# A fused cross-attention and mixture-of-experts block: the dense stage in another order, three chunks of its head moved into attention batches

## The chip, the cores and the metric

One core of a Trainium2 chip. The metric is device time in microseconds of one execution of the program; the median of three runs is compared. A profile of one more execution gives the views shown here.

## The reference, cut to what matters

The block takes x (32 batches of 56 tokens, 128 features) and a context of 1500 keys per batch. `ln` has a gain and a shift, `plain_ln` has none.

```python
t = plain_ln(x)
# self-attention: the mask keeps the diagonal, so it is a linear map
t = ln1(t + (t @ wv + bv) @ wo + bo)
# cross-attention: 8 heads of 16 over 1500 keys
t = ln2(t + softmax(q(t) @ k(ctx) / 4) @ v(ctx) @ mha_out)
# dense: 128 -> 512 -> 128
t = ln3(t + relu(t @ lin1 + b1) @ lin2 + b2)
x = x + tanh(g_xattn) * t
h = plain_ln(x)
for l in range(4):                       # 4 layers of 4 experts, the best 2 weighted
    logits = h @ router[l] + rb[l]
    w = normalised_top2(softmax(logits))
    xe = plain_ln(h) * g[l, e] + b[l, e]                # per expert e
    h = sum_e w[e] * (h + gelu(xe @ w1[l, e] + b1) @ w2[l, e] + b2)
x = x + tanh(g_ffn) * h
```

## The kernel before, in words

All 1792 tokens stay on the chip. Features lie on partitions (`f_t`) or tokens do (`x_tm`, `y_tm`, `z_tm`; 16 tiles of 112 tokens). Five engines have hand-written streams, tied by semaphores; the order of each stream is the order of its calls in the source. Products run on TensorE (PE, `block.tensor`, L1128 on), with eight banks of PSUM for results. DVE is VectorE, ACT is ScalarE, POOL is GpSimd, SP issues loads.

**Attention** (`sequence(b, par)` on each engine, 32 batches). PE (L1353) forms scores of batch b in three thirds, and between them the maxima, values and keys of the batches after it, so that it has other work while ACT takes an exponential of a third (`probabilities`, L686). DVE reads the maxima (`maximum`, L845, twelve in six pairs), then finds the shift of the next batch (`shift`, L851), for which PE waits in `spread_shift` (L1197). ACT copies values (`value_copy`, L627) and keys; `copy_sums` (L694) takes the weighted result of a batch out of bank 4, and `weighted` (L1225) of the next batch waits for that copy (`o_copied`) before it writes the bank again. POOL splits the context in two halves (`t_high`, `t_low`), casts keys (`key_half`) and divides by the sums (`divide`, L445). Each bank has a role through attention: 0 to 3 scores, 4 the weighted values, 5 and 6 maxima, 7 (and 6) keys and values.

**The dense stage** works on four chunks (`CHUNKS`) of 8 batches, 448 tokens, in four tiles of 112. For one chunk:

- `project` (L1408, PE): two products of 448 columns; `to_residual` (L950, DVE) adds the result to `f_t`.
- `to_tokens` (L1149, PE): four transposes; `variances(LN_TWO)` (L807, DVE): statistics of each token; `scale` (L381, POOL): the power -1/2; `normalise` (L607, ACT): four activations.
- `to_features` (L1143, PE): four transposes back; `gained` (L616, ACT) applies the gain and the shift.
- first dense layer: four products of 448 columns (L1455), a ReLU on ACT behind each (L742); second layer: four products that add up in one bank (L1468); `to_residual` again (`dense_residual`, L1020).
- `to_tokens`, statistics, `scale(LN_THREE)` and `normalise(LN_THREE)`; then `outer_residual` (L958, DVE) adds to x and takes the statistics of the outer norm; `scale(LN_OUTER)` and `normalise(LN_OUTER)`.
- **routing**: `e_statistics` (L967, DVE), `normalise_e` (L509, POOL, some 18 small steps in a chain), `transposes_e` (L1421, PE), `split_xt` (ACT L720, DVE L975) into a high and a low half, `logits` (L1431, PE), `compare_experts` and `rank_experts` (DVE), `gaps` (POOL), `gate` (ACT, tanh), `weigh_experts` (POOL).

The statistics of routing (`e_stats_s`), its normalised tokens (`z_grp`) and the bank of its transposes exist once, so that routing m+1 waits for routing m at each of these places.

A loop over s (one on each engine: L563, L732, L1026, L1445) runs these steps as a pipeline, chunk s entering while chunk s-1 is in its dense layers. It starts when attention has ended. Routing of chunks 0 and 1 is in that loop, that of 2 and 3 in the first expert group.

**Expert groups** (`group(l, g)`): layer l, chunk g, experts e = 0 to 3. `hidden` (L1483, PE): twelve products of 448 columns; four Gelus and a cast on ACT (`unit`, L754); `low_parts` (L1051, DVE) forms the low half; `output` (L1499, PE) of the expert before; `accumulate` (L1056, DVE). Among these stands the routing of the chunk that the next layer needs, and POOL splits the weights of the next layer in eight pieces (`split_piece`, L450), two in each group. In group 0 of layer 0 PE also folds a bias (`fold_b1_rows`, `fold_b1_columns`), between which DVE copies the rows (`copy_b1`).

Of the kernel before, what the change touches and what calls it, by code (L numbers as in the profile page):

```python
# [31 lines left out]
def flamingo_block(nc, x, ctx_t, squares, columns, rows, dense, moe_columns, w1, w2, b2, out):  # L32
# [23 lines left out]
    with es:  # L56
# [89 lines left out]
        ffh = [region(c, HW).rearrange("p (q n) -> p q n", q=FT) for c in range(CHUNKS)]  # L146
# [23 lines left out]
        e_stds, lg_biases = sb("e_stds", [P, 2, CT]), sb("lg_biases", [P, 2, CT, EXPERTS])  # L170
# [33 lines left out]
        ff_back = sem("ff_back")  # L204
# [70 lines left out]
        def late(l, g):  # L275

            if is_int(g) and g < 2:
                if g == 0:
                    return follower(l - 1, CHUNKS - 1) if l else None
                return follower(l, 0)  # L280
            return follower(l, g - 1)
# [8 lines left out]
        def seq_pairs(engine, step):  # L290
# [7 lines left out]
            step(B - 1, 1)  # L298

# [52 lines left out]
        def _(pool):  # L352
# [126 lines left out]
            def sequence(b, par):  # L479
                if b < B - 2:  # L480
                    t_high(b + 2, par)
                    t_low(b + 2, par)
                    key_half(b + 2, par, 0)
# [79 lines left out]
            for s in range(CHUNKS + 1):  # L563
                if s >= 2:
                    scale(LN_OUTER, s - 2)
                if s < CHUNKS:
                    scale(LN_TWO, s)
                if s >= 1:
                    scale(LN_THREE, s - 1)
                if s == CHUNKS:  # L570
                    gaps(0)
                if s >= 2:
                    normalise_e(s - 2, 0, lambda i: y_tm[0:TP, CT * (s - 2) + i, :])
            weigh_experts(0, 0)
            scale(LN_OUTER, CHUNKS - 1)

            def group(l, g):
                f, r = follower(l, g), settled(l, g)
                if r is not None:
                    gaps(r[0])  # L580
                if f is not None:
                    if l == 0 and g == 0:
                        normalise_e(f[0], f[1], lambda i: y_tm[0:TP, CT * f[2] + i, :])
                    else:
                        normalise_e(f[0], f[1], lambda i: y_grp[0:TP, i, :])

                        TS(y_tm[0:TP, chunk(f[2]), :], y_grp[0:TP], ones32[0:TP, 0:1], 1.0, mul, mul).then_inc(y_saved, 1)
                if l < LAYERS - 1:
                    if g == 0:
                        split_ready(l + 1)  # L590
                    split_piece(l + 1, 2 * g)
                if r is not None:
                    weigh_experts(*r)
                if l < LAYERS - 1:
                    split_piece(l + 1, 2 * g + 1)
# [7 lines left out]
        def _(act):  # L603
# [96 lines left out]

            def sequence(b, par):
                probabilities(b, 0, par)
                if not is_int(b, 0):
                    copy_sums(b - 1)
                if not is_int(b, B - 1):
                    value_copy(b + 1, 1 - par, 0, 1)
                probabilities(b, 1, 1 - par)
                if not is_int(b, B - 1):
                    value_copy(b + 1, 1 - par, 1, GROUPS)
                keys = not (is_int(b) and b >= B - 2)  # L710
                if keys:
                    key_copy(b + 2, par, 0, 1)
                probabilities(b, 2, par)
                if keys:
                    key_copy(b + 2, par, 1, GROUPS)

            seq_pairs(act, sequence)
# [14 lines left out]
            for s in range(CHUNKS + 1):  # L732
                if s >= 1:
                    act.wait_ge(x2_tr, s)
                    gained(s - 1, 2, ln2_s, x2_tr_evac)
                if s >= 2:
                    normalise(LN_THREE, s - 2, bank_tiles(5), z_tm)
                if s >= 1:
                    for q in range(FT):
                        k = (s - 1) * FT + q  # L740
                        act.wait_ge(ff1_mm, k + 1)
                        nc.scalar.activation(ffh[s - 1][:, q, :], bank[3 + k % 2][:, 0:CW], ACT.Relu, bias=l1b_s[:, q:q + 1]).then_inc(ff1_act, 1)  # L742
                if s >= 3:
# [871 lines left out]
```

## Time and profile before

| | us |
|---|---|
| median of three runs | 914.74 (911.97 to 914.75) |
| the profiled execution | 913.32 |
| its span, first to last instruction | 910.9 |
| PE busy | 854.8 |
| DVE, ACT, POOL busy | 619.3, 583.4, 597.9 |

The span is cut into 40 slices, and the page gives each engine a digit of busy tenths for each. Views of the trace then list instructions in order of time, with their duration, and in square brackets how long the engine had been idle and who released it; others sum what ran in a stretch. Times are from the start of the span. A matmul of 32-bit numbers is recorded as two instructions.

### The profile page before, as it was taken

Reading aid. Unit: us, or ns where it says so; the run is one execution under the profiler, and the core shown is the slowest. Engines: PE = TensorE matmul, PEld = TensorE weight load, DVE = VectorE, ACT = ScalarE, POOL = GpSimd, SP = SyncE. Lnnn points to the kernel's source line nnn. Section 1 sums busy time; section 2 is a strip of 40 time slices with the busy share of each in tenths; the row PEclk is TensorE's granted clock in tenths of the full one; section 3 lists DMA queues with packets and bytes.
Section 4 is the critical chain, followed back from the end, with each engine's and each line's share of the span. In section 5 each row is a group of like instructions: output and inputs, shape, how many; then the busy total and the mean of one; then the engine's idle time right before and its main releaser. Section 6 shows DMA issues by size and latency. Waiting matters only on the chain.

```text
span 910.9 us, 36619 instructions
## 1 busy us (share of the span) xinstructions
PE 854.8 (94%) x16188; PEld 629.5 (69%) x16188; DVE 619.3 (68%) x1191; ACT 583.4 (64%) x787; POOL 597.9 (66%) x878
## 2 busy tenths in 40 slices
PE   4899999999999999999977868999999999999997
PEld 3567777777776777777753336877777777777876
DVE  6656666666666666666644656688778877887765
ACT  3656566666666666666644538777677767777774
POOL 6656675676566567566691557998878887886110
PEclk9999999999999999999999899999999999999999
DMA  8012112212211221221010000010101010000000
GB/s 295 34 37 70 62 46 71 71 37 71 71 49 60 71 69 39 71 71 37 4 58 38 1 1 1 1 48 0 48 1 48 0 47 2 2 0 2 12 11 20
DMA packets 10349, 38.33 MB, mean 42 GB/s; under 512 B 1112, under 2 KB 4824, under 8 KB 9184
## 3 DMA queue, kind: packets, MB, share of 16 engines
q1 hardware_dynamic: 9776, 35.39, 11.3%
q8 instruction: 119, 1.95, 0.8%
q10 hardware_dynamic: 432, 0.81, 0.3%
q14 instruction: 22, 0.18, 0.1%
HBM read 35.28 MB, written 0.92 MB: 40 GB/s over the span
## 4 chain that ended last, share of the span: by engine, by line
PE 80%; DVE 11%; ACT 4%; POOL 2%; issue 2%; DMA 1%; SPq 0%; DVEq 0%; ACTq 0%; POOLq 0%
PE psum L1131 69%; PE psum L1238 7%; DVE part_max L849 4%; PE psum L1215 3%; ACT q_region L766 1%; DVE stats L810 1%; DVE q_region L1054 1%; ACT q_region L771 1%; DMA x_tm<-in_x 1%; PE psum L1428 1%; DVE neg L856 1%; POOL ln_scale L385 1%; DVE neg_max L854 1%; ACT q_region L692 1%; DVE y_tm L1074 0%
## 5 line engine op out<-in xcount | busy, mean ns | idle before, releaser
L849 DVE TENSOR_REDUCE part_max<-psum 112x2 f32<-112x1000 f32 x192 | 230.5, 1201 | 132.0 <-PE psum L1131 132.0
L405 POOL TENSOR_TENSOR q_region<-q_region,ones 128x500 f16<-128x500 f32 x96 | 97.7, 1019 | 148.7 <-ACT q_region L625 148.7
L1054 DVE TENSOR_TENSOR q_region<-q_region 128x1792 f16<-128x1792 f32 x64 | 136.0, 2125 | 82.2 <-ACT q_region L771 82.1
L692 ACT ACTIVATE q_region<-psum 125x1792 f32<-125x1792 f32 x96 | 159.7, 1663 | 49.9 <-PE psum L1131 49.9
L766 ACT ACTIVATE q_region<-psum,b_fold 128x448 f32<-128x448 f32 x256 | 145.4, 632 | 70.0 <-PE psum L1131 68.6
L1131 PE MATMUL psum<-q_region 128*112 128x128 f16 (+2 forms) x1920 | 168.5, 246 | 0.0
L1131 PEld LDWEIGHTS psum<-q_region 128*112 128x112 f16 (+1 forms) x1920 | 128.3, 124 | 31.3 <-issue 0.8
L771 ACT CAST q_region<-q_region 128x1792 f16<-128x1792 f32 x64 | 107.9, 1686 | 2.0
L1131 PEld LDWEIGHTS psum<-q,q_region 32*125 32x125 f32 x3072 | 105.4, 184 | 0.5 <-issue 0.3
L1131 PE MATMUL psum<-q,q_region 32*125 32x112 f32 x3072 | 105.0, 268 | 0.1
L1238 PE MATMUL psum<-q_region 125*32 125x56 f32 x6144 | 102.2, 215 | 1.1 <-ACT q_region L692 0.8
L1238 PEld LDWEIGHTS psum<-q_region 125*32 125x32 f32 x6144 | 83.2, 110 | 25.6 <-issue 22.2
L625 ACT ACTIVATE q_region<-psum 128x500 f32<-128x500 f32 x96 | 56.6, 589 | 67.4 <-PE psum L1131 67.4
L399 POOL TENSOR_TENSOR t_lo<-t,t_hi 128x1500 f16<-128x1500 f32 x32 | 97.3, 3039 | 2.6
L1131 PE MATMUL psum<-w_hi,q_region 128*112 128x128 f16 x1024 | 96.3, 219 | 0.0
L1131 PEld LDWEIGHTS psum<-w_hi,q_region 128*112 128x112 f16 x1024 | 93.5, 130 | 1.0
L631 ACT ACTIVATE q_region<-psum 125x512 f32<-125x512 f32 x96 | 57.2, 596 | 55.5 <-PE psum L1131 55.5
L1131 PE MATMUL psum<-w_lo,q_region 128*112 128x128 f16 x512 | 92.4, 219 | 0.0
L1131 PE MATMUL psum<-q_region,q 32*112 32x500 f16 x384 | 77.2, 399 | 3.4 <-DVE part_max L849 2.3
L1131 PE MATMUL psum<-kv_hi,t_hi 128*125 128x128 f16 x384 | 79.4, 238 | 0.0
L1131 PE MATMUL psum<-kv_lo,t_hi 128*125 128x128 f16 x384 | 73.2, 222 | 0.0
L1131 PE MATMUL psum<-q_region,w_hi 128*128 128x448 f16 (+1 forms) x256 | 70.6, 358 | 2.7 <-ACT q_region L766 2.7
(179 smaller groups left out, 1650.5 us busy)
## 6 DMA issues: line engine op xcount, KB each, us to landing
t<-in_ctx_t SPq DMA_DIRECT2D x32, 750.0 KB, 4.3
w_raw<-in_w SPq DMA_DIRECT2D x8, 1024.0 KB, 4.8
x_tm<-in_x SPq DMA_DIRECT2D x4, 224.0 KB, 7.0
out<-x_tm SPq DMA_DIRECT2D x4, 224.0 KB, 2.5
squares_s<-in_squares ACTq DMA_DIRECT2D x1, 576.0 KB, 5.1
dense_s<-in_dense SPq DMA_DIRECT2D x1, 512.0 KB, 11.6
rows_s<-in_rows ACTq DMA_DIRECT2D x1, 201.0 KB, 7.5
b_raw<-in_b SPq DMA_DIRECT2D x8, 2.0 KB
```

The lines of the kernel that those rows point to most:

```text
L399: T(t_lo[par][:, :], t32[par][:, :], t_hi[par][:, :], sub).then_inc(t_split, 1)
L405: T(k16[par][:, keys], k32[par][:, keys], ones32[:, 0:1].to_broadcast([P, KW]), mul).then_inc(k16_done, 1)
L625: nc.scalar.activation(k32[par][:, r * KW:(r + 1) * KW], bank[K_BANKS[r]][:, 0:KW], ACT.Copy, scale=1.0 / WS).then_inc(k_done, 1)
L631: nc.scalar.activation(v_own[par][0:KP, GT * g:GT * (g + 1), :, 0:HD], bank[V_BANKS[g]][0:KP, :].rearrange("p (t h w) -> p t h w", t=GT, h ...
L692: nc.scalar.activation(probs[ring][0:KP, :, :], psum[0:KP, 0:STRIPS, 0:QW], ACT.Exp).then_inc(prob_done, 1)
L766: nc.scalar.activation(h32[par][:, q, :], bank[q][:, 0:CW], ACT.Gelu, scale=1.0 / WS, bias=b1_fold[l % 2][:, k:k + 1]).then_inc(gelu_done, 1)
L771: nc.scalar.copy(h_hi[par], h32[par]).then_inc(hhi_done, 1)
L849: V.tensor_reduce(out=part_max[0:PAIR, st:st + 2, r], in_=psum[0:PAIR, 5:7, 0:KW], axis=AX.X, op=ALU.max).then_inc(max_read, 1)
L1054: V.tensor_tensor(h_lo[par], h32[par], h_hi[par], sub).then_inc(hlo_done, 1)
L1131: return nc.tensor.matmul(dst, lhs, rhs, start=start, stop=stop)
L1215: nc.tensor.matmul(bank[st][0:KP, 0:QW].rearrange("p (t n) -> p t n", t=GT), scale_h[rows, 0:KP], shift16[par][rows, None, :].to_broadcast ...
L1238: last = nc.tensor.matmul(bank[4][st * SR:(st + 1) * SR, half * NQ:(half + 1) * NQ], v_own[par][0:KP, t, 2 * st + half, :], probs[ring][0: ...
```

## The change

In attention, on batch b with `c, part = asked(b)`, that is for chunk c in the batches 8c + 9 to 8c + 12: part 0 projects chunk c into bank 4 and adds the residual; part 1 turns it to tokens in bank 4, which ACT copies out, and DVE takes the statistics, POOL the scale; in part 2 ACT normalises; in part 3 PE turns it back and ACT applies the gain. That is done for chunks 0 to 2. The first three dense products of chunk 0 go into the last batch. The loop over s is gone: each engine has a written order for what is left (chunk 3's head, the dense layers of all chunks, routing of chunk 0). Routing of chunks 1 to 3 goes into groups 0 and 1 of layer 0. The pieces of layer 1's weights go 3, 3 and 2 into groups 1 to 3. The first two `output_bias` come ahead of the last sums on DVE. ACT's loop over batches is written out. Router terms have four slots instead of two. `late` no longer returns a routing for group 1 of layer 0.

```diff
-        ffh = [region(c, HW).rearrange("p (q n) -> p q n", q=FT) for c in range(CHUNKS)]
+        ffh = [region(c, HW).rearrange("p (q n) -> p q n", q=FT) for c in (1, 0, 2, 3)]
...
-            slot = m % 2
+            slot = m % 4
...
+        def asked(b):
+            c, part = divmod(b - (CB + 1), CB)
+            return (c, part) if 0 <= c < CHUNKS - 1 else (None, None)
+        ASK_BANK, LAST_BANK = 4, 7
+        def dense_bank(c, q):
+            return q % 2 if c else (5, 6, 7, 0)[q]
+        def dense_back(c):
+            return 4 + c % 2
```

POOL, in a batch, behind t_low:

```diff
+                    if part == 1:
+                        scale(LN_TWO, c)
```

POOL, in place of the loop over s:

```diff
+            scale(LN_THREE, 0)
+            scale(LN_TWO, CHUNKS - 1)
+            scale(LN_OUTER, 0)
+            scale(LN_THREE, 1)
+            first_routing(0)
+            scale(LN_OUTER, 1)
+            scale(LN_THREE, 2)
+            first_routing(1)
+            gaps(0)
+            scale(LN_THREE, 3)
             weigh_experts(0, 0)
-            scale(LN_OUTER, CHUNKS - 1)
+            scale(LN_OUTER, 2)
+            scale(LN_OUTER, 3)
+            first_routing(2)
+            gaps(1)
+            weigh_experts(1, 1)
+            first_routing(3)
```

POOL, groups of layer 0 (none in group 0):

```diff
+                if l == 0 and g == 1:
+                    cuts = 0, 1, 3
+                elif l == 0:
+                    cuts = (3, 4, 6) if g == 2 else (6, 7, 8)
```

ACT, in a batch:

```diff
                 probabilities(b, 0, par)
                 copy_sums(b - 1)
+                if part == 1:
+                    tokens_copy(c, ASK_BANK)
+                if part == 3:
+                    second_gained(c, ASK_BANK)
                 value_copy(b + 1, 1 - par, 0, 1)
                 probabilities(b, 1, 1 - par)
                 value_copy(b + 1, 1 - par, 1, 2)
+                    if part == 2:
+                        second_norm(c)
                 value_copy(b + 1, 1 - par, 2, 3)
```

ACT, group 0 and group 1 of layer 0, behind unit e:

```diff
+                        if e == 0:
+                            gate(0)
+                            third_norm(CHUNKS - 1)
+                        if e == 1:
+                            split_xt(1, 1)
+                            outer_norm(2)
+                        if e == 2:
+                            outer_norm(CHUNKS - 1)
+                        if e == 3:
+                            gate(1)
+                            split_xt(2, 2)
+                    if second:
+                        if e == 1:
+                            split_xt(CHUNKS - 1, CHUNKS - 1)
+                        if e == 3:
+                            gate(2)
```

DVE, in a batch:

```diff
                     maximum(b + 1, j)
+                    if j == 1:
+                        if part == 0:
+                            asked_residual(c, ASK_BANK)
+                        if part == 1:
+                            tile_statistics(c)
+                    if part == 1 and j == 3:
+                        token_variances(LN_TWO, c)
```

DVE, in place of the loop over s:

```diff
+            dense_residual(0)
+            third_variances(0)
+            asked_residual(CHUNKS - 1, LAST_BANK)
+            tile_statistics(CHUNKS - 1)
+            token_variances(LN_TWO, CHUNKS - 1)
+            outer_residual(0)
+            dense_residual(1)
+            third_variances(1)
+            output_bias(2)
+            routing_statistics(0)
+            outer_residual(1)
+            output_bias(3)
+            dense_residual(2)
+            third_variances(2)
+            split_xt(0, 0)
+            routing_statistics(1)
+            dense_residual(3)
+            compare_experts(0)
+            rank_experts(0)
+            third_variances(3)
+            outer_residual(2)
```

DVE, groups 0 (start) and 1 (second) of layer 0:

```diff
+                    if start and e == 2:
+                        compare_experts(1)
+                        rank_experts(1)
+                    if second and e == 1:
+                        compare_experts(2)
+                        rank_experts(2)
...
                     low_parts(l, g, e)
                     if start and e == 0:
                         outer_residual(CHUNKS - 1)
+                    if start and e == 1:
+                        split_xt(1, 1)
...
                             e_statistics(f[0], lambda i: y_grp[0:TP, i, :])
+                        if second:
+                            split_xt(2, 2)
...
+                    if start and e == 1:
+                        routing_statistics(2)
+                    if start and e == 3:
+                        routing_statistics(CHUNKS - 1)
```

PE, in a batch, behind the second maxima:

```diff
+                    if part == 0:
+                        pe.wait_ge(o_copied, b)
+                        project(c, ASK_BANK)
+                    if part == 1:
+                        pe.wait_ge(o_copied, b)
+                        asked_tokens(c, ASK_BANK)
+                    if part == 3:
+                        pe.wait_ge(o_copied, b)
+                        asked_features(c, ASK_BANK)
```

PE, in place of the loop over s:

```diff
+            dense_rows(0, 3)
+            dense_out(0)
+            dense_rows(1, 0)
+            dense_rows(1, 1)
+            dense_tokens(0)
+            dense_rows(1, 2)
+            project(CHUNKS - 1, LAST_BANK)
+            dense_rows(1, 3)
+            asked_tokens(CHUNKS - 1, LAST_BANK)
+            dense_rows(2, 0)
+            dense_out(1)
+            dense_rows(2, 1)
+            dense_tokens(1)
+            dense_rows(2, 2)
+            asked_features(CHUNKS - 1, LAST_BANK)
+            dense_rows(2, 3)
+            dense_rows(3, 0)
+            dense_rows(3, 1)
+            dense_out(2)
+            dense_rows(3, 2)
+            dense_rows(3, 3)
+            transposes_e(0, 0)
+            dense_tokens(2)
+            dense_out(3)
+            logits(0, 0, 0)
+            dense_tokens(3)
```

PE, groups 0 (start) and 1 (second) of layer 0:

```diff
                     hidden(l, g, e)
                     if start and e == 1:
+                        transposes_e(1, 1)
+                    if second and e == 1:
+                        logits(2, 0, 2)
+                    if second and e == 3:
+                        logits(CHUNKS - 1, 0, CHUNKS - 1)
...
                     if start and e == 2:
+                        logits(1, 0, 1)
...
+                    if start and e == 3:
+                        transposes_e(2, 2)
+                    if second and e == 1:
+                        transposes_e(CHUNKS - 1, CHUNKS - 1)
```

In the last batch PE has `dense_rows(0, 0)` to `dense_rows(0, 2)` behind the weighted products, and ACT the ReLUs `dense_hidden(0, 0)` to `dense_hidden(0, 2)`. `dense_rows`, `dense_out` and `dense_tokens` are the first layer (one product), the second layer and the turn to tokens, `third_variances` and `third_norm` the statistics and the normalisation of the third norm, `asked_tokens` and `asked_features` those of the second norm; each waits for its input and for its bank.

## Rows read from the trace of the kernel before

**Rows 1.** The page: busy time of the engines, and PE in 40 slices of the span.

```profile
PE 854.8 (94%) x16188; PEld 629.5 (69%) x16188; DVE 619.3 (68%) x1191; ACT 583.4 (64%) x787; POOL 597.9 (66%) x878
...
PE   4899999999999999999977868999999999999997
```

**Rows 2.** Windows: attention batch, dense stage, group 1: us, busy by engine, granted clock, DMA.

```profile
170.30:183.67 13.37, 13.30 (x362) 9.64 (x361) 8.78 (x12) 8.36 (x10) 8.53 (x10) 1.00 0.18 61
475.69:560.85 85.16, 62.11 (x269) 32.08 (x269) 49.06 (x193) 41.57 (x86) 41.77 (x94) 0.90 0.04 13
560.85:591.98 31.13, 31.13 (x405) 25.53 (x406) 20.96 (x48) 24.21 (x33) 28.22 (x54) 1.00 0.01 2
```

**Rows 3.** Waits of PE: attention (20 to 455), expert groups (560 to 900).

```profile
PE psum L1131 <- DVE part_max L849: 2.1, 2, 1.3
...
PE psum L1131 <- DVE b_fold L869: 1.8, 3, 0.7
```

**Rows 4.** Timeline of PE in the dense stage: start, us, instructions (idle before, releaser).

```profile
475.62 1.77 PE L1131 MATMUL psum<-qo,squares_s 128*128 128x448 f32 x4
...
494.67 0.65 PE L1153 MATMUL psum<-ident,f_t 128*112 128x128 f32 x4
495.16 0.55 PE L1146 MATMUL psum<-ident,z_tm 112*128 112x112 f32 x4
495.54 0.93 PE L1131 MATMUL psum<-qo,squares_s 128*128 128x448 f32 x2
...
504.64 3.27 PE L1131 MATMUL psum<-q_region,dense_s 128*128 128x448 f32 x8
```

**Rows 5.** Timeline of one attention batch: PE's second maxima, ACT's copy of bank 4.

```profile
186.58 0.42 PE L1131 MATMUL psum<-q_region,q 32*112 32x500 f16 x2
...
186.75 0.24 ACT L699 COPY o_raw<-psum 128x112 f32<-128x112 f32 x1
```

**Rows 6.** Timeline of PE in the last attention batch: one of three such waits.

```profile
467.45 0.41 PE L1215 MATMUL psum<-shift,scale_h 32*125 32x448 f16 x4 [0.86 <-ACT q_region L692]
```

**Rows 7.** Timeline of DVE and ACT in the dense stage.

```profile
477.43 0.69 DVE L952 SCALAR_TENSOR_TENSOR f_t<-psum,columns_s,f_t 128x448 f32<-128x448 f32 x1 [0.23 <-PE psum L1131]
...
478.86 0.89 DVE L810 BATCH_NORM_STATS2 stats<-psum 112x6 f32<-112x128 f32 x4 [0.74 <-PE psum L1153]
...
500.08 0.69 DVE L962 TENSOR_TENSOR z_tm<-z_tm,rows_s 112x512 f32<-112x512 f32 x1 [0.92 <-ACT z_tm L612]
...
502.93 0.16 DVE L817 TENSOR_SCALAR ln_var<-mv 112x4 f32<-112x4 f32 x1
...
482.04 1.50 ACT L612 ACTIVATE z_tm<-psum,ln_shift,ln_scale 112x128 f32<-112x128 f32 x4 [6.05 <-POOL ln_shift L386]
```

**Rows 8.** Timeline of PE: a long wait, first expert matmul, first output of an expert.

```profile
500.62 3.29 PE L1131 MATMUL psum<-f_t,dense_s 128*128 128x448 f32 x4 [2.33 <-ACT q_region L742]
...
542.14 0.54 PE L1131 MATMUL psum<-q_region,w_hi 128*128 128x448 f16 x2
...
553.70 0.23 PE L1131 MATMUL psum<-b_parts,ones_w 128*112 128x128 f16 x1 [0.90 <-DVE q_region L1054]
```

**Rows 9.** Timeline of POOL: a routing's first, fifth and last step; one beside DVE's split.

```profile
545.92 0.20 POOL L516 TENSOR_TENSOR m_sum<-e_stats_s 112x4 f32<-112x4 f32 x1
...
546.72 0.22 POOL L520 TENSOR_SCALAR e_neg<-m_sum 112x4 f32<-112x4 f32 x1
...
549.94 1.74 POOL L534 TENSOR_SCALAR z_grp<-y_tm,e_scale,e_shift 112x128 f32<-112x128 f32 x4
...
580.14 2.02 DVE L1054 TENSOR_TENSOR q_region<-q_region 128x1792 f16<-128x1792 f32 x1 [0.43 <-ACT q_region L771]
...
580.23 2.02 POOL L520 TENSOR_SCALAR e_neg<-m_sum 112x4 f32<-112x4 f32 x1
```

**Rows 10.** Timeline of ACT: the table load and a later gate.

```profile
546.23 1.28 ACT L766 ACT_TABLE_LOAD   x1
...
580.02 0.20 ACT L727 ACTIVATE gap<-gap 112x4 f32<-112x4 f32 x1
```

More of the change, by code:

```diff
@@ L275, in late @@
         def late(l, g):
[L277 to L280, printed above, removed]
+            if l == 0 and g < 2:
+                return None
+            if is_int(g, 0):
+                return follower(l - 1, CHUNKS - 1)
             return follower(l, g - 1)
@@ L561, in _ @@
             pool.wait_ge(w_loaded, 16)
[L563 to L573, printed above, removed]
-            weigh_experts(0, 0)
@@ L577, in group, with pieces @@
+            scale(LN_OUTER, 3)
[3 more added lines that the diff above has]
+            first_routing(3)
+            def pieces(l, k0, k1):
+                for k in range(k0, k1):
+                    split_piece(l + 1, k)
             def group(l, g):
                 f, r = follower(l, g), settled(l, g)
-                if r is not None:
+                if l == 0 and g == 0:
+                    return
+                if l == 0 and g == 1:
+                    cuts = 0, 1, 3
+                elif l == 0:
+                    cuts = (3, 4, 6) if g == 2 else (6, 7, 8)
+                else:
+                    cuts = 2 * g, 2 * g + 1, 2 * g + 2
+                first = l == 0 and g == 1
+                if r is not None and not first:
@@ L580, in group @@
                     gaps(r[0])
                 if f is not None:
[L582 to L587, printed above, removed]
+                    normalise_e(f[0], f[1], lambda i: y_grp[0:TP, i, :])
@@ L588, in group @@
+                    TS(y_tm[0:TP, chunk(f[2]), :], y_grp[0:TP], ones32[0:TP, 0:1], 1.0, mul, mul).then_inc(y_saved, 1)
+                if first:
+                    gaps(r[0])
                 if l < LAYERS - 1:
-                    if g == 0:
+                    if g == (0 if l else 1):
                         split_ready(l + 1)
-                    split_piece(l + 1, 2 * g)
+                    pieces(l, cuts[0], cuts[1])
                 if r is not None:
@@ L774, in group @@
                 f = follower(l, g)
-                start = l == 0 and is_int(g, 0)
+                start, second = l == 0 and g == 0, l == 0 and g == 1
                 r = settled(l, g)
@@ L1085, in group @@
                 f = follower(l, g)
-                start = l == 0 and is_int(g, 0)
+                start, second = l == 0 and g == 0, l == 0 and g == 1
                 p = late(l, g)
@@ L1097, in group @@
                     if start and e == 1:
-                        split_xt(CHUNKS - 2, CHUNKS - 2)
+                        split_xt(1, 1)
+                    if second and e == 2:
+                        split_xt(CHUNKS - 1, CHUNKS - 1)
                     if e:
@@ L1383, in sequence @@
                 weighted(b, par, 0, par, 2, 4)
+                if not more:
+                    dense_rows(0, 1)
                 if more:
@@ L1395, in sequence @@
                 weighted(b, par, 1, 1 - par)
+                if not more:
+                    dense_rows(0, 2)
                 if keys:
@@ L1519, in group @@
                 f = follower(l, g)
-                start = l == 0 and is_int(g, 0)
+                start, second = l == 0 and is_int(g, 0), l == 0 and is_int(g, 1)
                 p = late(l, g)
```

267 lines of the change are left out of this document (143 added, 124 removed).

## The prediction, made before the changed kernel ran

> **What bounds the kernel now.** I read the page first: TensorE (PE) is busy 94% of the 910.9 us span, and after the first slices the only dip in its line lies in slices 21 to 25 [rows 1]. The windows then price the stages. An attention batch takes 13.37 us with PE busy 13.30; there DVE, ACT and POOL are each free for over 4.5 us. From late in expert group 0 to the end of group 1 PE is busy 31.13 of 31.13 us. The stretch between, 85.16 us, has PE busy 62.11 and a mean granted clock of 0.90 [rows 2]. The waits agree: in attention PE's largest named wait sums to 2.1 us over two cases, and in the expert stage to 1.8 us over three [rows 3]. So on both sides of the dense stage, PE work added is time added; inside it 23 us are idle and some 8 more are lost to half clock, and only these can be won. PE's work is the same before and after, apart from how it overlaps: the change earns what idle time it fills, less what new waits it makes.
>
> **The sum** is made against the profiled execution, 913.32 us (span 910.9), which lies 1.4 us under the median 914.74. The measurement of this kernel tells about 0.3%, 2.7 us, from no change.
>
> **Attention, nine batches.** Chunks 0 to 2 move projection, tokens and features into batches 9 to 12, 17 to 20 and 25 to 28 (one of each four, part 2, gives PE nothing). On PE: two 448-column matmuls, 1.77 us as shown; four transposes to tokens, start to next start 0.49; four to features, 0.38 [rows 4]. That is 2.6 us a chunk by spacing, 3.0 by durations. Each of the three PE pieces first waits for bank 4 to be copied: PE reaches the place at 187.0 us in the batch shown, and ACT's copy ends at 186.99 [rows 5], so I take 0.15 us each and no less than nothing. PE's second wait, ahead of the next product into bank 4, comes two score blocks later; the residual (0.69 us on DVE [rows 7]) is long done. Of what moves to the others: DVE gets 0.69 us in part 0 and a variance of 1.6 in part 1, ACT a copy, a normalisation of 1.5 or a gain, POOL two small steps; queued behind them are the maxima (DVE), the value copies and exponentials (ACT), the key casts (POOL). The 4.5 us free cover all, except that the variance ends beside the fifth maximum and holds the shift, for which PE waits: 0.25 us. Sum per chunk 2.6 to 3.0 + 0.45 + 0.25, so **+10 us**. Ends: 7.3 (spacing alone, less what small waits absorb) and 15 (the waits grow to 1 us each where DVE or ACT is late).
>
> **The last batch.** Three of chunk 0's first-layer matmuls (0.78 each: eight records of the second layer, four such matmuls, take 3.27 [rows 4]) sit where PE waited 0.86 for an exponential; such waits stand at 467.45, 470.51 and 474.13 [rows 6]. They cost nothing; if the exponential came earlier, 0.78 each.
>
> **The dense stage.** Before, the end of the last weighted product (475.69) to the first expert matmul (542.14 [rows 8]) is 66.4 us. I lay the new order on PE, 0 at 475.69, with 0.78 per first-layer matmul, 3.12 per second layer, 0.5 per transposition, and a handover at each wait. First-layer matmul 3 and the ReLU behind it end at 1.6; second layer 0 ends at 4.7; two of chunk 1, tokens 0, one more, projection 3 and the last of chunk 1 at 9.9; tokens 3 at 10.6; one of chunk 2 at 11.3; second layer 1 at 14.4; one more at 15.2. Here DVE is late: its queue has chunk 3's statistics and the whole outer residual of chunk 0 (500.08 to 503.09, 3.0 us [rows 7]) ahead of the residual that tokens 1 needs, so PE waits until 18.3. A wait of 2.33 us before was followed by matmuls at half clock (1.2 of 2.4 GHz), 3.29 us for two where 1.56 is the rule [rows 8]: 1.7 lost, which I take once here. Then tokens 1 to the first-layer end of chunk 2 at 22.5, two of chunk 3 at 24.1, second layer 2 at 27.2, two more at 28.8. The next wait is POOL's routing of chunk 0: it can start only at 23.7, after DVE's statistics, and takes 6.6 (5.76 by the rows below and some blocked steps), so PE goes on at 30.5. Transposes, tokens 2, second layer 3, logits and tokens 3 end at 36.1. **66.4 becomes 36: -30.4.** Ends: -36 (none but the first wait) and -24 (two further waits of 3 us).
>
> **Expert groups 0 and 1.** From the first expert matmul to 591.98 (the end of group 1 on PE, by the window [rows 2]) is 49.8 us before. After, the first output needs 8.0 us from the first hidden layer (11.6 before, 542.14 to 553.70 [rows 8], as its Gelu waited for a gate): 3.6 won. But everything of routing 1 to 3 is now queued on POOL in a line: routing 1, gaps, third scale, weights, two outer scales, routing 2, gaps, weights, routing 3. A routing alone takes 5.76 us (545.92 to 551.68); beside DVE's split of a hidden layer a 0.22 us step took 2.02, as long as the split [rows 9]. I take 5.8 + 2 for the later ones. Chunk 3's third norm waits behind routing 1 and gaps on POOL, and DVE takes its outer residual (3.0) before it copies the folded biases that PE turns next: PE stands 5.0 us there (46.9 to 51.9 on the same clock) and 4.8 are lost, **+1.2** up to group 1. Then comes the step that I think decides: in group 1 DVE takes group 0's statistics before it splits chunk 2, and these wait until POOL has normalised chunk 3, since the statistics buffer is single. Routing 3 starts when DVE has chunk 3's statistics, at about 68.9 on the same clock, and ends at 76.6; DVE then needs 1.6, so logits 2 start at 78.2. PE stands before them from 73.0, after group 1's second hidden layer: **a wait of 5.3 us**, followed by half clock for 1.6. Extra PE work in the two groups (transposes and logits moved in) is 1.1. Sum 1.2 + 5.3 + 1.6 + 1.1, **+9.2 us**. Ends: +1 (routing unhindered and started earlier) and +14 (it takes the 9 us that two such collisions make).
>
> Left at nothing: ACT's loop written out (ACT is 4.5 us free per batch), output_bias in DVE's idle last batch, the router's four slots, ffh's other region (no copy), and weight pieces at 3, 3, 2 a group (POOL resumes in phase after the stall; without it, about 2 us in group 2).
>
> Tanh runs after Gelu at 580.02 with no table load beside it; the one load in the expert stage, 1.28 us at 546.23, is the change to Gelu [rows 10]. So gate 0, moved behind Gelus, costs its 0.2 us. 
>
> **Rivals.** (1) *No stall in group 1*: routing 3 is there in time. For it: the late steps can shift by a few us, and a pure routing is 5.76. Against: three routings share one queue. Then the last part is +2, the time **895**. (2) *The dense stage stays a chain of handovers*: DVE's fixed order, not PE, sets the pace, with waits like that before tokens 1 at each chunk. For it: a variance to its normalisation takes 478.86 to 482.04, 3.2 us, plus 1.5 on ACT [rows 7]. Against: four chunks' matmuls lie between. It then shortens by 24 instead of 30, **908.5**. (3) *Slower*: the bank-4 handover. Each inserted piece has PE wait for ACT and DVE in an otherwise gapless batch; if a piece exposes the residual's handover (0.69 us + 0.1) and puts the maxima late by the 1.3 us that PE's longest wait on them was [rows 3], that is 2.1 more for each of nine, +19 instead of a few tenths: **921**. It decides from 1.2 us more per piece (11.2 / 9). Against: the free time per batch. (4) The change not doing what it says: the mapping of batches gives three chunks, so I give this nothing; *no measurable change* is left to a sum of misses.
>
> **Chances.** Forecast 0.62, rival 1 0.17, rival 2 0.13, rival 3 0.05, no change 0.03. The unknowns (-3/+5, -6/+6, -8/+5) seldom fall the same way: together about 8. The range 893 to 910 takes in the forecast, rival 2 and nearly all of rival 1. Faster 0.92 (the first three), same 0.03, slower 0.05.
>
> **What would show it.** Batches 9, 10 and 12 longer by 1.9, 0.9 and 0.6 us, batch 11 as before at 13.37, and so for the other two chunks; the first expert matmul some 30 us closer to the last weighted product; POOL's last routing with DVE's statistics waiting on it, and PE idle for 5 us before logits 2. Wrong would be: nine batches longer by over 2 us each; PE idle in most gaps between dense matmuls; or no wait in group 1.

## The result, and the profile after

The changed kernel takes **899.86 us** (median of four, 898.13 to 903.2); the kernel before, on the same chip, 914.14 (911.97 to 914.75). The ratio is 0.985, interval 0.982 to 0.988. The forecast was 902.0, range 893 to 910. The profiled execution took 900.55 us with a span of 898.8, against 913.32 and 910.9.

The span falls by 12.1 us. Laid out along the marks that both traces have:

| stretch, us | before | forecast | after |
|---|---|---|---|
| start to DVE's first `neg_max` | 47.8 | as before | 48.7 |
| to its last `neg_max` (31 batches) | 415.1 | 425.1 | 422.7 |
| to the end of the last weighted product | 12.8 | as before | 11.6 |
| to the first expert matmul | 66.4 | 36.1 | 35.4 |
| to the end of group 1 | 49.8 | 59.0 | 61.1 |
| rest | 318.9 | as before | 319.2 |

The page of the changed kernel, engines and PE's slices, against [rows 1]:

```profile
PE 852.6 (95%) x16188; PEld 630.9 (70%) x16188; DVE 620.0 (69%) x1191; ACT 585.1 (65%) x791; POOL 598.6 (67%) x878
...
PE   4899999999999999999999877999999999999997
```

The work is the same; the dip in PE's line is now three slices instead of five. PE's idle time, span less busy, falls from 56.1 to 46.2 us, which is 9.9 of the 12.1; its busy time falls by 2.2. The windows price it. Columns: stretch, length, busy time of PE, PEld, DVE, ACT, POOL (instructions), granted clock, DMA share, GB/s. After, the four batches that carry chunk 0's head, then the dense stage, then groups 0 and 1:

```profile
169.97:184.93 14.96, 14.90 (x367) 10.40 (x365) 9.45 (x13) 8.36 (x11) 8.51 (x10) 1.00 0.17 55
184.93:198.85 13.92, 13.83 (x367) 10.08 (x365) 10.15 (x23) 8.86 (x12) 9.75 (x12) 1.00 0.17 59
198.85:212.21 13.36, 13.30 (x363) 9.64 (x361) 8.77 (x12) 9.77 (x15) 8.51 (x10) 1.00 0.20 61
212.21:226.02 13.81, 13.75 (x367) 10.04 (x365) 8.78 (x13) 8.98 (x12) 8.53 (x10) 1.00 0.18 60
483.09:518.51 35.42, 30.16 (x109) 15.56 (x103) 22.18 (x92) 18.73 (x42) 19.27 (x43) 0.95 0.08 30
518.51:579.65 61.14, 50.54 (x531) 38.53 (x529) 39.94 (x117) 39.78 (x60) 45.47 (x100) 0.89 0.01 1
```

and the last two stretches in the kernel before:

```profile
475.69:542.14 66.45, 47.76 (x162) 23.82 (x162) 36.44 (x150) 28.84 (x63) 27.82 (x59) 0.90 0.05 17
542.14:591.98 49.84, 45.47 (x516) 33.79 (x515) 33.58 (x91) 36.95 (x54) 42.17 (x89) 0.97 0.01 1
```

Read length minus busy PE. In the batches it stays at 0.06 to 0.09 us, as before (0.07 [rows 2]): what a batch grows by is PE work alone, no wait. The batches of chunks 1 and 2 grow as these do, to within 0.02 us. In the dense stage PE's idle time falls from 18.7 to 5.3, which is 13.4 of the 31.0; of the busy time that left the stage, 7.7 us went with the three heads into attention and some 2.3 (3 of 0.78) with three first-layer matmuls into the last batch. In groups 0 and 1 it rises from 4.4 to 10.6, and PE's busy time by 5.1 for 1.1 us of work moved in: the rest is half clock, 0.89 granted against 0.97.

The waits behind the 5.3 and the 10.6, from the timeline of PE after the change (idle before and releaser in brackets):

```profile
484.83 3.27 PE L1269 MATMUL psum<-q_region,dense_s 128*128 128x448 f32 x8 [0.72 <-ACT q_region L758]
...
500.74 0.65 PE L1291 MATMUL psum<-ident,f_t 128*112 128x128 f32 x4 [2.50 <-DVE f_t L1025]
...
511.88 0.60 PE L1624 MATMUL psum<-ident,z_grp 112*128 112x112 f32 x4 [0.70 <-POOL z_grp L552]
...
513.59 0.65 PE L1291 MATMUL psum<-ident,f_t 128*112 128x128 f32 x4 [1.11 <-DVE f_t L1025]
...
526.80 0.23 PE L1269 MATMUL psum<-b_parts,ones_w 128*112 128x128 f16 x1 [2.10 <-DVE q_region L1181]
...
533.19 1.87 PE L1269 MATMUL psum<-ident,b_rows 128*128 128x4 f32 x8 [3.31 <-DVE b_rows L953]
...
561.08 0.25 PE L1269 MATMUL psum<-rw_hi,q_region 128*112 128x4 f16 x1 [4.90 <-DVE q_region L1107]
```

At 500.74 PE stands before tokens 1, for a residual that DVE runs behind the outer residual of chunk 0. At 533.19 it stands for the bias rows, which DVE copies behind the outer residual of chunk 3. At 561.08 it stands before logits 2, for the split of chunk 2. The chain behind that last wait, in the timelines of POOL and of DVE after the change:

```profile
553.53 2.00 POOL L541 TENSOR_TENSOR lg_biases<-e_mean,rw_sum 112x16 f32<-112x16 f32 x1
...
557.79 1.74 POOL L552 TENSOR_SCALAR z_grp<-y_tm,e_scale,e_shift 112x128 f32<-112x128 f32 x4
```

```profile
559.63 0.87 DVE L1102 BATCH_NORM_STATS2 e_stats_s<-y_grp 112x6 f32<-112x128 f32 x4 [3.14 <-POOL z_grp L552]
560.42 0.61 DVE L1107 TENSOR_TENSOR q_region<-psum,q_region 128x448 f16<-128x448 f32 x1
```

DVE has idled 3.14 us for POOL to finish routing 3 (559.53), takes group 0's statistics, and only then the split, which ends at 561.03; PE goes on 0.05 us later. All waits here are those of one profile; a second one of the same kernel, below, has others in the dense stage.

### The profile page after: what moved, and what is told of

It reads as the page before. It is cut to its first block and busy times, and to the rows that moved or that the text cites. A ratio compares the mean times of both kernels' runs of the same rounds, so it can differ in the third digit from the quotient of the medians.

```text
span 898.8 us, 36427 instructions
## 1 busy us (share of the span) xinstructions
PE 852.6 (95%) x16188; PEld 630.9 (70%) x16188; DVE 620.0 (69%) x1191; ACT 585.1 (65%) x791; POOL 598.6 (67%) x878
## 5 line engine op out<-in xcount | busy, mean ns | idle before, releaser
L1269 PE MATMUL psum<-w_hi,q_region 128*112 128x128 f16 x1024 | 98.5, 221 | 0.0
L1269 PEld LDWEIGHTS psum<-w_hi,q_region 128*112 128x112 f16 x1024 | 95.7, 132 | 0.9
L1269 PE MATMUL psum<-kv_hi,t_lo 128*125 128x128 f16 x384 | 72.7, 222 | 0.0
```

The source lines that it names most:

```text
L1269: return nc.tensor.matmul(dst, lhs, rhs, start=start, stop=stop)
```

## The experiments

The theory to test: each step that waits in a fixed queue costs its wait on PE and a stretch of half clock behind it. The main rival: these waits are symptoms, and to remove one moves it along the chain. All variants change the changed kernel, which is called *the change* here. Its own time, in two sessions of four runs each, is 899.86 and 900.06. The first four variants were timed beside the kernel before, but not beside the change. The stretches and waits given are those of one profile each.

**Split of chunk 2 ahead of group 0's statistics** (DVE, group 1).

```diff
                     if start and e == 1:
                         split_xt(1, 1)
+                    if second and e == 0:
+                        split_xt(2, 2)
...
                             e_statistics(f[0], lambda i: y_grp[0:TP, i, :])
-                        if second:
-                            split_xt(2, 2)
```

> DVE's split of chunk 2 in expert group 1 goes ahead of group 0's statistics; nothing else moves. Theory A (the 4.9 us wait of PE before logits 2 is made by DVE's order: the split, ready long before, sits behind statistics that wait for POOL's routing 3): the wait before logits 2 falls below 0.5 us, the half clock behind it goes with it, and the span falls by 4 to 7.4 us, less a wait of up to 2 us at the next output of an expert. Theory B (POOL's routing 3 holds PE in any case, through the transposes of chunk 3 or the outputs): the wait moves by one or two steps and the span falls by under 1.5 us.

896.05 us (ratio 0.979, 0.977 to 0.982; kernel before, beside it, 914.76). The waits of PE from 484 to 600 us:

```profile
PE psum L1269 <- DVE q_region L1181: 4.9, 4, 2.1
PE psum L1291 <- DVE f_t L1025: 2.7, 2, 2.5
PE psum L1624 <- POOL z_grp L552: 2.5, 1, 2.5
PE psum L1269 <- DVE b_rows L953: 2.1, 1, 2.1
```

The 4.9 us for the split (L1107) are gone, and the same two groups take

```profile
520.92:576.37 55.45, 49.49 (x531) 37.62 (x529) 39.53 (x117) 39.42 (x59) 41.92 (x92) 0.91 0.01 2
```

5.7 us less than the 61.14 of the change: the wait was made by the order of DVE's queue, as the prediction had it, and one line takes it away. Of the whole time less is seen, 3.8 us between the medians, which are of different sessions and with ranges (894.7 to 899.7, 898.1 to 903.2) that just overlap. The kernel profiled lost 1.6 us again in its dense stage, which took 37.0 us in place of 35.4.

**No heads of chunks 0 to 2** (`asked` returns nothing; the waits on them are set to match, which is not shown). It leaves out their projection, residual and second norm.

```diff
-            return (c, part) if 0 <= c < CHUNKS - 1 else (None, None)
+            return None, None
```

> Leaves out projection, residual and second norm of chunks 0 to 2, so their dense layers get other data; the rest runs as it did. Theory A (an inserted head costs PE its own matmuls, start to next start, and nothing waits): all attention batches take 13.37 us, the last weighted product ends 7.4 us earlier, the span falls by 7 to 8 us. Theory B (the heads also hold up DVE, ACT or POOL so that batches without a head are longer too, or the long written-out ACT stream costs something): attention is then still longer than before the change by over 0.5 us with the heads gone.

One execution: 891.59 us. The view of the maxima by tile (count, durations, first and last start), of the change and of this variant:

```profile
L944 DVE TENSOR_REDUCE neg_max<-part_max x32: 166/166/167, 48.7 to 471.5; 112x4 f32<-112x12 f32 x32
```

```profile
L944 DVE TENSOR_REDUCE neg_max<-part_max x32: 166/166/166, 46.8 to 461.6; 112x4 f32<-112x12 f32 x32
```

422.7 against 414.8 us: attention is 7.9 us shorter, of which 0.3 lies between the second and the third of these maxima, where no head is. The other 7.6 to 7.7 are the three heads, 2.6 each, the spacing of their matmuls. The wait before logits 2 stays (5.2 us), so the heads have no part in it.

**Chunk 1's dense residual ahead of chunk 0's outer residual** (DVE).

```diff
-            outer_residual(0)
             dense_residual(1)
+            outer_residual(0)
```

> On DVE the dense residual of chunk 1 goes ahead of the outer residual of chunk 0. Theory A (a PE wait in the dense stage is time lost): the 2.5 us wait before tokens 1 and its half clock go, the first expert matmul comes 3.5 to 4.4 us earlier and the span falls by as much. Theory B (POOL's routing of chunk 0 sets the pace behind it): the wait before tokens 1 goes, but PE waits 4 to 5 us instead of 0.7 before the transposes of chunk 0, and the span stays within 1 us.

900.24 us (0.983, 0.980 to 0.986), no gain. The wait before tokens 1 fell, and two others came, on PE's timeline:

```profile
501.36 0.60 PE L1284 MATMUL psum<-ident,z_tm 112*128 112x112 f32 x4 [0.93 <-ACT z_tm L651]
...
506.12 3.35 PE L1269 MATMUL psum<-f_t,dense_s 128*128 128x448 f32 x4 [3.22 <-ACT f_t L658]
```

and ACT, between the two:

```profile
503.29 1.65 ACT L651 ACTIVATE y_tm<-x_tm,ln_shift,ln_scale 112x128 f32<-112x128 f32 x4 [1.46 <-POOL ln_shift L401]
504.84 0.62 ACT L758 ACTIVATE q_region<-psum,columns_s 128x448 f32<-128x448 f32 x1
```

ACT has the outer norm of chunk 0 in its queue ahead of the gain of chunk 3, and waits there 1.46 us for POOL's scale, which comes from the outer residual that was put back. The same 3 us of outer residual hold PE by another way. The time is theory B's; the place of the new wait is neither theory's, as POOL's routing of chunk 0 is not what PE waits for.

**Chunk 2's head back in the dense stage**, two chunks in attention. Of the edit, `asked` and PE are shown; ACT, DVE and POOL take the head at the matching places.

```diff
-            return (c, part) if 0 <= c < CHUNKS - 1 else (None, None)
+            return (c, part) if 0 <= c < CHUNKS - 2 else (None, None)
...
             dense_rows(0, 3)
+            pe.wait_ge(ff1_act, 3)
+            project(2, LAST_BANK)
             dense_out(0)
+            asked_tokens(2, LAST_BANK)
...
             dense_rows(1, 2)
+            asked_features(2, LAST_BANK)
```

> Chunk 2's head goes back from attention into the dense stage, ahead of chunk 3's, in the new order; chunks 0 and 1 stay in attention. Theory A (moving a head only moves PE work, which costs 2.5 us in either place, and the new order is what earns the time): attention shorter by 2.5 us, dense stage longer by 2.5, span within 1 us. Theory B (a head in the dense stage adds links to the chain of DVE, POOL and ACT that PE waits for): attention shorter by 2.5 us, dense stage longer by 5 to 8, span longer by 2.5 to 5.5 us.

906.15 us (0.991, 0.989 to 0.993), 6.1 to 6.3 more than the change. One batch that now carries nothing (batch 26), and the dense stage:

```profile
401.51:414.88 13.37, 13.31 (x363) 9.64 (x361) 8.78 (x13) 8.36 (x11) 8.53 (x10) 1.00 0.20 62
...
482.04:527.08 45.04, 35.19 (x115) 18.47 (x115) 24.08 (x102) 21.54 (x47) 20.56 (x47) 0.89 0.07 24
```

Attention gets 2.5 us back, and the dense stage grows from 35.4 to 45.0: one head there costs 9.6 us, of which 2.6 are its matmuls, more than even theory B's 5 to 8. PE idles 9.9 us in place of 5.3, and the clock falls from 0.95 to 0.89. So this head earns its place in attention: it takes the links of a chain, not only its matmuls, to where other work covers them. That holds for one head at one place in the order; what the new order earns with all the heads left in the dense stage was not run.

The next ones were timed side by side with the change among them; two, named below, side by side later.

**The change once more.**

> The changed kernel as it is, timed beside the three others so that they can be held against it in one session. Both theories: 898 to 903 us. Its profile also says whether the last attention batch runs at the full clock each time (one stretch of half clock, some 3 us long, lay there in three of the variants and not in the first profile): theory A, that this falls by chance, sees the batch between 10.7 and 12.3 us from its first maxima to its last weighted product; theory B, that the variants' edits cause it, sees 10.7 again.

899 to 903 us, median 900.06. Its profile had half clock in the last attention batch, where the first one had 1.00 throughout:

```profile
472.00:474.00 2.00, 0.51 (x9) 0.41 (x13) 1.21 (x4) 0.00 (x0) 1.92 (x3) 0.98 0.00 0
474.00:476.00 2.00, 2.00 (x45) 1.81 (x41) 0.00 (x0) 0.06 (x1) 2.00 (x3) 0.50 0.40 78
```

PE had stood idle for three quarters of 2 us before, in the same two waits (1.29 and 0.43 us) that the first profile has there. This batch then took 13.3 us from its last `neg_max` to the end of its weighted products (472.2 to 485.5), where the first profile has 11.6. It comes and goes with one kernel, so that it is no effect of an edit (theory A), and spans of single profiles are to be compared by stage.

The dense stage differs too. The first profile has half clock from some 502.0 to 505.5, behind the wait before tokens 1; this one has full clock throughout and two longer waits in its place, for ACT's gain of chunk 3 and for POOL's routing of chunk 0:

```profile
485.44:520.79 35.35, 28.36 (x111) 14.82 (x104) 22.00 (x91) 18.62 (x42) 18.79 (x41) 1.00 0.09 30
```

```profile
506.69 1.77 PE L1269 MATMUL psum<-f_t,dense_s 128*128 128x448 f32 x4 [1.03 <-ACT f_t L658]
...
515.47 0.61 PE L1624 MATMUL psum<-ident,z_grp 112*128 112x112 f32 x4 [2.49 <-POOL z_grp L552]
```

It is as long as in the first profile, 35.35 against 35.42 us, with 1.8 us less of PE's busy time and 1.7 more of waiting. At that place the half clock cost nothing, since PE would have waited for the other engines instead.

**Bias copy and fold earlier** (DVE, group 0).

```diff
+                    if start and e == 1:
+                        fold_b1(1, 7)
                     low_parts(l, g, e)
                     if start and e == 0:
+                        copy_b1(1, 7)
                         outer_residual(CHUNKS - 1)
...
                     if start and e == 1:
-                        fold_b1(1, 7)
                         routing_statistics(2)
```

> VectorE copies the next layer's bias rows to SBUF ahead of chunk 3's outer residual, and folds them ahead of the low parts, so that the folded biases are there when TensorE comes to them. Theory A (what is won there is given back in the next group, because logits 2 wait for VectorE behind group 0's statistics, and those for GpSimd's routing 3, which isn't moved): the wait of 3.3 us for the folded biases goes, the wait before logits 2 grows from 4.9 us to 7 to 9, and the time is 0 to 3 us under the changed kernel. Theory B (the wait is paid once and for all, with the half clock that follows it): 4.5 to 6.5 us under the changed kernel, and the wait before logits 2 stays at about 4.9 us.

898.56 us (0.981, 0.978 to 0.984); runs 896.0 to 899.0 against 898.9 to 903.2. Groups 0 and 1 take 57.35 us, 4.0 less than the 61.37 of the change, profiled beside it. The wait for the bias is gone, one of 1.75 us for logits 1 has come, and that before logits 2 is 4.60. The time, 1.5 us under the change, lies in theory A's range (0 to 3) and not in theory B's, but theory A's reason falls: the wait before logits 2 did not grow, since routing 3 begins from DVE's statistics of chunk 3, and these start 29.4 us after the first expert matmul in place of 32.5. The gain in the stage is near theory B's, and part of it is paid again before logits 1.

**Both edits.**

> Both edits: the split of chunk 2 ahead of group 0's statistics, and the bias copy and fold earlier. Theory A (each wait costs its own length and the stretch of half clock behind it, and with the statistics out of the way nothing ties the group to GpSimd): no wait of over 2.2 us in the two expert groups, the first expert matmul to the last transposes of group 1 in 50 to 52 us (60.7 in the changed kernel, 55.0 with the split alone), and 8 to 11 us under the changed kernel. Theory B (with the split earlier, group 0's products become bound by VectorE's low parts, and the bias edit only moves the wait there): 54 to 56 us for the groups and 4 to 6 us under the changed kernel.

895.61 us (0.979, 0.976 to 0.982): 4.5 under the change, as theory B has it in size, not the 8 to 11 of theory A. The same kernel once more, beside the next one:

> The two edits once more (split of chunk 2, bias copy and fold earlier), to be held against the next one in one session: 893 to 898 us by both theories, with a wait of 3.0 us of TensorE ahead of logits 1 that ends with VectorE's split of chunk 1.

892.92 us (0.977, 0.972 to 0.981). The window of its groups 0 and 1:

```profile
514.90:569.57 54.67, 47.77 (x531) 37.18 (x529) 39.58 (x117) 39.30 (x60) 42.99 (x96) 0.94 0.01 2
```

Its timeline of PE at the one long wait, and of DVE ahead of it:

```profile
532.39 0.18 PE L1271 MATMUL psum<-rw_hi,q_region 128*112 128x4 f16 x1 [2.99 <-issue]
```

```profile
525.92 0.69 DVE L1092 TENSOR_TENSOR z_tm<-z_tm,rows_s 112x512 f32<-112x512 f32 x1 [2.27 <-ACT z_tm L651]
...
529.73 2.03 DVE L1181 TENSOR_TENSOR q_region<-q_region 128x1792 f16<-128x1792 f32 x1 [0.72 <-ACT q_region L850]
531.67 0.62 DVE L1107 TENSOR_TENSOR q_region<-psum,q_region 128x448 f16<-128x448 f32 x1
```

The trace names "issue" for the 2.99 us, but PE starts 0.10 us after DVE's split of chunk 1 has ended (532.29): it waits for that. The split stands behind a low part, and that behind chunk 3's outer residual, which began 2.27 us late, when ACT had the third norm. So the bias wait came back, almost whole, as a wait for the next thing in DVE's queue. The groups take theory B's 54 to 56 us, and its cause, the low parts, has a share: the split ran straight behind a low part of 2.03 us. Theory A's limit of 2.2 us for any wait is broken.

**The split of chunk 1 ahead of that low part, too** (DVE, group 0).

```diff
                     if start and e == 1:
                         fold_b1(1, 7)
+                        split_xt(1, 1)
                     low_parts(l, g, e)
...
-                    if start and e == 1:
-                        split_xt(1, 1)
```

> As the one before, with VectorE's split of chunk 1 ahead of the low parts of the second expert of group 0. Theory A (the bias wait came back as this wait because VectorE stands behind chunk 3's outer residual, and the low parts of 2.0 us lie between it and the split): the wait ahead of logits 1 falls from 3.0 us to about 1.5, the split comes 0.6 us after ScalarE's cast, and the time falls by 1 to 2 us. Theory B (the low parts are what TensorE needs next, so that they only wait in the split's place): the wait ahead of logits 1 falls, a wait for low parts of 0.5 to 1.5 us comes behind it, and the time stays within 0.7 us.

894.96 us (0.980, 0.975 to 0.984), not faster than the 892.92 beside it. On PE:

```profile
532.90 0.18 PE L1270 MATMUL psum<-rw_hi,q_region 128*112 128x4 f16 x1 [0.25 <-issue]
...
534.88 0.24 PE L1270 MATMUL psum<-b_parts,ones_w 128*112 128x128 f16 x1 [1.23 <-DVE q_region L1181]
```

2.99 becomes 0.25, and 1.23 for the low part comes 2 us later: theory B, by the waits. The groups take 53.92 us, 0.75 less. The time is 2.0 us longer, outside both theories' sizes, with ranges that overlap (893.6 to 897.2, 890.9 to 894.4); the profiles differ before the groups as well, as the last batch here had half clock and that of the kernel beside it had none.

**Both edits and the residual first.**

> Both edits and chunk 1's dense residual ahead of chunk 0's outer residual on VectorE. Theory A (the dense stage is a chain of hand-overs over three engines, and to take VectorE's part of the wait before tokens 1 away only uncovers ScalarE's gain of chunk 3): within 1 us of the kernel with the two edits. Theory B (the place of the residual costs the 2.5 us that TensorE waits): 2 to 4 us under it.

897.27 us (0.980, 0.977 to 0.983), 1.7 over both edits alone, with ranges that overlap. PE waits 3.22 us for ACT's gain of chunk 3, as in the single edit. That is theory A's mechanism, and theory B's gain of 2 to 4 us is not there.

The kernel with both edits (bias and split of chunk 2) beats the change and the kernel before: 890.9 to 898.3 us in eight runs, against 898.1 to 903.2 in eight of the change. That it also beats the split alone (896.05) is not shown.

## Why the prediction was right, and where it missed

- **The bound.** It held that PE's idle time and half clock between attention and group 1 is all that can be won. The stages bear out the idle time: -31.0 in the dense stage, other terms mostly a price for it, and 9.9 of the 12.1 us of span are PE's idle time. The half clock was not won but moved, 17 us of it before and after (the windows are in the last section): four of five stretches lay in the dense stage before, one of three does after, the two longest are in the expert groups.
- **Attention, +10, measured +7.6.** The step that failed is the waits. The batches grew by 1.59, 0.55, 0 and 0.44 us, 2.6 a chunk, where 1.9, 0.9, 0 and 0.6 were forecast. The matmuls themselves were sized right in sum (1.77, 0.49 and 0.38 were taken), and the 0.45 for bank 4 and the 0.25 for the shift, 2.1 for three chunks, did not come. PE's idle time per batch stayed under 0.1 us. The lower end, spacing alone at 7.3, was nearest; and rival 3 falls, as no piece exposed a handover.
- **The last batch, 0, measured -1.1** in this profile (12.8 to 11.6); another profile of the same kernel has 13.3. In the timeline of before, the 32 score products at 470.75 took 1.62 us where those at 467.69 took 1.03, and the last 64 weighted products took 1.56 from start to end where the others took 0.99; together that makes up the 1.1. Why they were slow there is not shown.
- **The dense stage, -30.4, measured -31.0.** The term is right, its parts less so. The wait before tokens 1 was 2.50 us (3.1 forecast), and 0.72 came unforecast in both profiles. Behind it the prediction adds up 1.7 for half clock and 1.7 for routing 0. The first profile has half clock with waits of 0.70 (routing 0) and 1.11, the second has none and waits of 1.03 and 2.49 (routing 0), at the same length: what the clock takes, the waits give back, so that the hand-overs set the pace from tokens 1 on. That is rival 2's mechanism in one part of the stage; its size, 42 us and 908.5 in all, falls. The variant with one head put back shows what more of it would have looked like. That DVE's outer residual is what PE waits for was right, but the cure is not to move it: ACT then waits for it instead.
- **Groups 0 and 1, +9.2, measured +11.3.** The waits came where they were put: 3.31 for the bias (5.0 forecast) and 4.90 before logits 2 (5.3), the latter for the reason given, so rival 1 falls. The step that missed is the half clock, forecast at 1.6 for one stretch. PE's busy time rose 5.1 us, of which 1.1 is added work: about 4 us, with two stretches of almost 7 us each at half clock in place of one of 3.4. Idle time rose by 6.2 (1.2 + 5.3 forecast).
- **The sum.** Of 1.6 us between forecast and profile, the waits in attention gave 2.4 and the last batch 1.1 too much, the groups took 2.1 back; the rest is the start (+0.9), the dense stage (-0.6) and what lies around the span. The time was met in part because terms missed in opposite directions.
- **Gate 0 behind Gelus, no table load.** This held. ACT after the change:

```profile
519.34 1.28 ACT L845 ACT_TABLE_LOAD   x1 [0.58 <-PE psum L1269]
520.64 2.21 ACT L845 ACTIVATE q_region<-psum,b_fold 128x448 f32<-128x448 f32 x4
...
526.74 0.20 ACT L798 ACTIVATE gap<-gap 112x4 f32<-112x4 f32 x1 [2.17 <-POOL gap L567]
```

The gate takes 0.20 us, 3.9 us after the end of four Gelus; more Gelus follow at 529.38, and the trace has no table load but that at 519.34 and one at 2.24 us. Read as in the prediction, the Trainium skill, "ScalarE: Activation LUTs", section "Table sets: the hidden batching unit", would have had two loads here; this trace has none, and the measurement decides.

- **POOL's steps beside DVE's split.** The routing was slowed as the rows of before said [rows 9]: routing 3's step at 553.53, which takes 0.22 us in most routings, took 2.00, beside a low part of DVE, which reads two inputs from SBUF, at 553.43 for 2.02. The Trainium skill, "GPSIMD Engine Reference", section "8. Key points", has the two engines share their SBUF interfaces and contend with such DVE instructions; the trace agrees.

## What to carry to other kernels

Work moved from a stage that is a chain into one where the engine never idles costs its own issue spacing, and returns its links as well: here 2.6 us for 9.6, for the one head that was put back. In the stage that is left, look in each engine's queue for what stands ahead of the step that the bottleneck waits for, and whether that step waits for a third engine; such an order was worth 5.7 us of its stage here for one moved line, and 3.8 between the medians. Moving one step does not help when the same late producer (here the outer residual) is awaited by another engine: the wait comes back under another name. Where hand-overs set the pace, a slower clock may cost nothing, so that a wait and a stretch of half clock are not to be added without a look at what comes behind them.

## What was not expected of the hardware

Single stretches of half clock lasted longer than in the kernel before. There five of them, each some 3.4 us long, add up to 17 us; after the change one such and two of almost 7 us, at the two longest waits, add up to the same. Windows inside the five of before, inside the three of after, and inside one of the variant with the split alone:

```profile
483.80:487.00 3.20, 3.20 (x8) 1.91 (x8) 0.68 (x1) 0.72 (x1) 0.00 (x0) 0.50 0.00 0
500.80:504.00 3.20, 3.20 (x6) 1.44 (x7) 2.18 (x11) 0.98 (x3) 0.83 (x1) 0.50 0.01 3
514.40:517.60 3.20, 2.96 (x4) 1.40 (x5) 2.58 (x12) 1.35 (x3) 2.85 (x7) 0.50 0.00 0
535.20:538.20 3.00, 3.00 (x8) 1.77 (x9) 0.63 (x1) 2.04 (x5) 1.03 (x2) 0.50 0.00 0
548.60:551.80 3.20, 3.20 (x10) 1.22 (x8) 0.33 (x1) 3.17 (x6) 3.01 (x8) 0.50 0.00 0
```

```profile
502.20:505.40 3.20, 3.20 (x8) 1.43 (x7) 3.03 (x14) 2.71 (x6) 1.41 (x2) 0.50 0.00 0
533.00:539.60 6.60, 6.41 (x23) 3.81 (x24) 4.68 (x12) 4.20 (x10) 3.71 (x10) 0.50 0.00 0
560.20:566.80 6.60, 5.72 (x55) 5.72 (x56) 4.43 (x13) 0.00 (x0) 5.36 (x14) 0.50 0.01 2
```

```profile
535.00:544.00 9.00, 9.00 (x55) 6.40 (x55) 6.36 (x21) 6.87 (x13) 5.84 (x16) 0.50 0.00 0
```

Apart from the end of a wait that reaches into some, PE is busy nearly all of each, and still at 1.2 GHz of its 2.4: in the last, 9 us of work at half speed, behind a wait of 2.1 us. Another wait of that length, the 2.10 us at 526.80 after the change, was followed by full clock. What starts or ends such a stretch was not tried.
